# Node blocks of 126 nodes, with the edge attributes in the two free rows, in a graph network kernel

**Trace summary.** How to read it: one execution, slowest core, us unless ns; L and a number is a source line. 1 busy time by engine, 2 the same in 40 slices (tenths; PEclk the granted TensorE clock), 3 DMA queues, 4 the chain that set the end, 5 groups by cost and what they waited for, 6 DMA issues and landing times. The chain is left out here.

```text
span 6476.5 us, 112764 instructions
## 1 busy us (share of the span) xinstructions
PE 4962.1 (77%) x28202; PEld 3616.4 (56%) x28559; DVE 4612.1 (71%) x17132; ACT 3308.1 (51%) x8567; POOL 3157.0 (49%) x3441
## 2 busy tenths in 40 slices
PE   4999999957777877784777777778377666667799
PEld 2444446835555655562656555556255555555588
DVE  8999993446777777775777677777477777777721
ACT  5888882025555555542555555555255555555520
POOL 2444446625555555532555555563255555555400
PEclk9999999979999999997999999999699999999999
DMA  2233347834444444422444444442233333333264
GB/s 57 62 90 103 114 119 262 308 96 99 105 103 106 105 106 106 107 64 64 104 102 105 104 102 105 105 107 66 65 98 100 101 101 102 101 100 101 74 161 115
DMA packets 606518, 695.46 MB, mean 107 GB/s; under 512 B 243043, under 2 KB 512656, under 8 KB 599802
## 3 DMA queue, kind: packets, MB, share of 16 engines
q0 software_dynamic: 128832, 362.75, 22.4%
q1 hardware_dynamic: 477370, 329.75, 18.5%
HBM read 589.91 MB, written 102.19 MB: 107 GB/s over the span
## 5 line engine op out<-in xcount | busy, mean ns | idle before, releaser
L982 POOL DMA_INDIRECT gath<-table,src_col x880 | 845.4, 961 | 892.0 <-issue 623.6
L982 POOL DMA_INDIRECT h<-table,src_col x880 | 840.7, 955 | 584.4 <-issue 584.4
L1121 PE MATMUL psum<-xr 128*128 x3520 | 1040.5, 398 | 36.1 <-ACT xr L1083 18.8
L1070 ACT CAST rows<-psum 128x128 bf16<-128x128 f32 x440 | 116.7, 265 | 1200.9 <-remote 762.6
L705 DVE SCALAR_TENSOR_TENSOR xr<-xr,gath,psum 128x259 f32<-128x259 f32 x1440 | 685.8, 476 | 27.1 <-PE psum L689 5.7
L1206 POOL DMA_INDIRECT gath<-table,src_col x440 | 423.3, 962 | 498.6 <-issue 335.1
L1121 PEld LDWEIGHTS psum<-xr 128*128 128x128 f32 x3520 | 550.5, 197 | 203.0 <-issue 54.3
L1007 DVE TENSOR_REDUCE seen<-psum 128x1 f32<-128x512 f32 x440 | 303.6, 690 | 496.2 <-PE psum L1132 357.4
L1001 DVE SCALAR_TENSOR_TENSOR zs<-zs,mean 128x256 f32<-128x256 f32 x1760 | 649.6, 423 | 0.0
L1206 POOL DMA_INDIRECT h<-table,src_col x440 | 421.9, 959 | 298.8 <-issue 298.8
L1122 PE MATMUL psum<-We,eaT 128*128 128x256 bf16 x1760 | 489.4, 278 | 0.0
(11 more groups left out here) (330 smaller groups left out, 11867.1 us busy)
## 6 DMA issues: line engine op xcount, KB each, us to landing
locrow<-g_locb SPq DMA_DIRECT2D x660, 128.0 KB
pairs<-xr SPq DMA_DIRECT2D x640, 115.5 KB
xr<-pairs SPq DMA_DIRECT2D x13, 1716.0 KB
gath<-table,src_col POOLq DMA_INDIRECT x1320
h<-table,src_col POOLq DMA_INDIRECT x1320
xr<-pairs SPq DMA_DIRECT2D x25, 832.0 KB
acc<-pairs SPq DMA_DIRECT2D x12, 1716.0 KB
xr<-pairs SPq DMA_DIRECT2D x13, 1584.0 KB
```

Source lines behind the costliest of these rows:

```text
L982: pool.indirect_dma_start(m.gath[r][:, j, :], None, table, bass.IndirectOffsetOnAxis(m.src_col[r][:, j:j + 1], 0)).then_inc(gathered[r], 16)
L1121: nc.tensor.matmul(zb[q][:, j, :], m.hot[r][:, j, :], blk(m.xr, b, 0, D), start=True, stop=False)
```

**Old kernel.**

- time, median of 3 (lowest, highest): 5435.96 us (5432.42, 5442.14)
- span of the profiled execution (no other time is kept of it): 6476.5 us
- TensorE, VectorE, ScalarE, GpSimd busy: 77%, 71%, 51%, 49%
- list of steps and matrices, 162 to 810 us: PE, DVE busy: 606.2 of 648, 633.2 of 648 us
- first GATv2 loop, 2018 to 2068 us: PE, DVE, ACT, POOL busy: 38.3, 36.6, 27.1, 29.1 of 50 us
- part of the GAT loop, 4700 to 5900 us: PE, DVE, ACT, POOL busy: 834, 931, 644, 687 of 1200 us
- GATv2, the four f32 tiles of the weighted sum: 2008.26 to 2010.00 us, 1.74 us
- the granted TensorE clock, mean: 0.948

**Computes.**

```python
h = relu(_layernorm(x)); x = x + segment_sum(edge_weight[:, None] * h[src], dst, N)

def _gatv2(x, src, dst, eattr, Wl, Wr, We, att, b, n):        # two of them, with self loops, batch norm, prelu
    xj = (x @ Wl)[src]
    h = leaky_relu(xj + (x @ Wr)[dst] + eattr @ We, 0.2)      # eattr: 2 numbers an edge, We: 2 x 256
    logits = h @ att
    ex = exp(logits - segment_max(logits, dst, n)[dst])
    return segment_sum(xj * (ex / segment_sum(ex, dst, n)[dst])[:, None], dst, n) + b

# GAT with 4 heads: logits from a_src[src] + a_dst[dst] only, the same softmax and sum
# GCN: sums of x with coefficients deg**-0.5, then relu(agg @ W.T + b)
```

**Change tried.** Blocks hold 126 nodes (`BR`) in 128 rows; there are still 25 blocks and 220 groups. Rows 126 and 127 of `xr` hold the two rows of `We` in f32, rows 126 and 127 of each one-hot matrix the two attributes of the edges, loaded from DRAM in f32. The bf16 parts of both, their staging, and the second matmul of `mix` are gone. Blocks of nodes are found with a multiplication by 1/126 and a rounding instead of a shift by 7. The table of blocks that the loops read into registers has rows of 20 words, one for 10 groups. In the split into bf16 parts, one-input instructions (copies, casts) become two-input ones, and the order of VectorE's stages changes. A semaphore increment on GpSimd goes.

```diff
+BR = P - 2
+TAB_BACK, TAB_ROW = 8, 20
...
@@ blocks_on
+        back = n - U if n > U else n if isinstance(turn, int) and turn == TURNS else 0
-            m.tab[0:1, bass.ds(first, n)], ...
+            m.tab[0:1, bass.ds(turn * TAB_ROW + TAB_BACK - back, n)], ...
@@ constants
-            for c in (1, 2):
-                for q in range(KE // 2):
-                    sp.dma_start(we_rep[c][2 * q:2 * q + 2, :], a[f"L1_gnn_We{c}"]).then_inc(replicated, 16)
...
-            dve.wait_ge(replicated, 16 * KE)
-            (eight instructions that split We into three parts)
@@ step_list
-                link(nc.vector.tensor_scalar(high, src, 7, None, ALU.logical_shift_right))
-                link(nc.vector.scalar_tensor_tensor(src.bitcast(F32), high, float(P), src, ALU.mult, ALU.subtract))
-                link(nc.vector.scalar_tensor_tensor(dst.bitcast(F32), dst, float(NB), high, ALU.mult, ALU.add))
+                link(nc.vector.tensor_scalar(blocks, ends, 1.0 / BR, HALF_LESS, ALU.mult, ALU.subtract))
+                link(nc.vector.tensor_scalar(blocks, blocks, ROUND, None, ALU.add))
+                link(nc.vector.tensor_scalar(blocks, blocks, ROUND, None, ALU.subtract))
+                nc.vector.scalar_tensor_tensor(src.bitcast(F32), src_block, float(BR), src, ALU.mult, ALU.subtract)
+                link(nc.vector.scalar_tensor_tensor(dst.bitcast(F32), dst, float(NB), src_block, ALU.mult, ALU.add))
+                link(nc.vector.scalar_tensor_tensor(dst.bitcast(F32), dst_block, float((P - BR) * NB), dst.bitcast(F32),
+                                                    ALU.mult, ALU.add))
@@ build_matrices, on SyncE and TensorE
-                sp.wait_ge(done, steps)
+                sp.wait_ge(done, steps & STEP_BITS)
@@ gatv2_loop
+                after(sp, hi_made, t, R)
-                sp.dma_start(m.eaT[r][0:KE, :], m.g_eaT[bass.ds(t, 1), :, :].rearrange("a k n -> (a k) n")
+                sp.dma_start(m.hot[r][BR:P, :, :], m.g_ea[bass.ds(t, 1), :, :].rearrange("a k (j e) -> (a k) j e", j=T)
-                pool.sem_inc(begun, 1)
...
             def high_part(t, u, turn, b):
-                dve.wait_ge(logits, t + 1)
+                dve.wait_ge(dotted, t + 1)
-                nc.vector.tensor_copy(hi, m.lg[:, 0:T]).then_inc(hi_made, 1)
+                nc.vector.tensor_tensor(hi, m.dots[:, :], m.lin[u % R][:, :], ALU.add).then_inc(hi_made, 1)
...
             def middle_part(t, u, turn, b):
-                dve.wait_ge(rest_made, t + 1)
-                nc.vector.tensor_copy(md, m.rest[:, 0:T]).then_inc(mid_made, 1)
+                dve.wait_ge(hi_made, t + 1)
+                nc.vector.tensor_tensor(md, m.lg[:, 0:T], hi, ALU.subtract).then_inc(mid_made, 1)
...
-                    nc.tensor.matmul(zb[q][:, j, :], m.hot[r][:, j, :], blk(m.xr, b, 0, D), start=True, stop=False)
-                    mm = nc.tensor.matmul(zb[q][:, j, :], m.eaT[r][:, e], m.We12[c][:, :], start=False, stop=True)
+                    mm = nc.tensor.matmul(zb[q][:, j, :], m.hot[r][:, j, :], blk(m.xr, b, 0, D), start=True, stop=True)
@@ gat_loop
-                nc.vector.tensor_copy(three_parts[u % 2][0], lgs[u % RG]).then_inc(hi_made, 1)
+                nc.vector.scalar_tensor_tensor(three_parts[u % 2][0], m.e4[:, :], SLOPE, m.e4[:, :], ALU.mult,
+                                               ALU.max).then_inc(hi_made, 1)
...
-                nc.vector.tensor_copy(blk(m.top, b, 0, H), kept).then_inc(top_set, 1)
+                new_hi, new_md, _ = top_parts_of[u % 2]
+                nc.vector.tensor_tensor(blk(m.top, b, 0, H), new_hi, new_md, ALU.add).then_inc(top_set, 1)
@@ gatv2_nodes
+            sp.dma_start(m.xr[BR:P, 0:NB, 0:D], mid(a[f"L1_gnn_We{c}"], NB)).then_inc(weights, 16)
+            sp.wait_ge(weights, 16)
...
+            nc.vector.memset(m.off_all[:, :], -BIG).then_inc(filled, 1)
```

More of the change, by code:

```diff
@@ L24 @@
 NP = NB * P
+BR = P - 2
+HALF_LESS = 0.5 - 0.5 / BR
+ROUND = 1.5 * 2.0 ** 23
 D = 256
@@ L43 @@
 EPS = 1e-5
-WE_PARTS = [(0, 6), (6, 10), (10, 12)]
-KE = 12
 CHUNKS = 5
@@ L61 @@
 STAGED = -(-STEPS // P) * P
+STEP_BITS = 8191
 HELD = SU
@@ L134, in load @@
     def load(first, n, turn):
+        back = n - U if n > U else n if isinstance(turn, int) and turn == TURNS else 0
         _, values = nc.values_load_multi_w_load_instructions(
-            m.tab[0:1, bass.ds(first, n)], engines=[engine], min_val=0, max_val=NB,
+            m.tab[0:1, bass.ds(turn * TAB_ROW + TAB_BACK - back, n)], engines=[engine], min_val=0, max_val=NB,
             skip_runtime_bounds_check_because="the list of groups has blocks 0 to NB only")
@@ L178 @@
     pass
[L181 to L186, removed]
 def constants(nc, m, a):
@@ L238, in _ @@
                     nc.vector.memset(m.adst3[:, :, :], 0.0),
[L239 to L242, removed]
+                    nc.vector.memset(m.parts[:, :], 0.0)):
                 ins.then_inc(step, 1)
@@ L250, in _ @@
             dve.wait_ge(step, count)
-            nc.vector.tensor_copy(m.mean_w[:, 1, :], m.real[:, 0:1].to_broadcast([P, P])).then_inc(step, 1)
+            for q in (0, 1):
+                nc.vector.tensor_copy(m.mean_w[:, q, :], m.real[:, q:q + 1].to_broadcast([P, P])).then_inc(step, 1)
             nc.vector.tensor_copy(m.tilesel[:, :, :], last(m.of_tile[:, :], P)).then_inc(step, 1)
             nc.vector.tensor_copy(m.edgesel[:, :, :], last(m.of_edge[:, :], P)).then_inc(step, 1)
-            dve.wait_ge(replicated, 16 * KE)
[L256 to L265, removed]
 LN_HALVES = [(0, NB // 2 + 2), (NB // 2 + 2, NB)]
@@ L376, in step_list @@
         loaded, step, spread, w_known = (st.sem(k) for k in ("loaded", "step", "spread", "w_known"))
-        stacked, group_ends, group_spread, listed, picked, laid = (
-            st.sem(k) for k in ("stacked", "group_ends", "group_spread", "listed", "picked", "laid"))
+        group_ends, group_spread, listed, picked, laid = (
+            st.sem(k) for k in ("group_ends", "group_spread", "listed", "picked", "laid"))
         ln_stats, ln_step, ln_root, ln_normed = (st.sem(k) for k in ("ln_stats", "ln_step", "ln_root", "ln_normed"))
-        we_part = we_staging(m)[2]
         sb, ps = m.list, m.ps[7]
@@ L419, in _ @@
             sp.wait_ge(laid, 16 * 2)
-            sp.dma_start(m.tab[0:1, 0:NG], m.block_of[0:NG].rearrange("(a g) -> a g", a=1)).then_inc(read, 16)
-            sp.wait_ge(read, 16 * 4)
-            sp.wait_ge(stacked, 16 * 2 * len(WE_PARTS))
+            by_turn = m.block_of[0:NG].rearrange("(a i u) -> a i u", a=1, u=U)
+            tab = m.tab[:, :].rearrange("a (i u) -> a i u", u=TAB_ROW)
+            sp.dma_start(tab[:, 0:TURNS, TAB_BACK:TAB_BACK + U], by_turn).then_inc(read, 16)
+            sp.dma_start(tab[:, 1:TURNS + 1, 0:TAB_BACK], by_turn[:, :, U - TAB_BACK:U]).then_inc(read, 16)
+            sp.wait_ge(read, 16 * 5)
         @block.gpsimd
@@ L432, in _ @@
         def _(pe):
-            pe.wait_ge(step, 5)
+            pe.wait_ge(step, 9)
             for j in range(7):
@@ L473, in _ @@
             f = t["ends_f"][:, :]
-            link(nc.vector.tensor_scalar(f, t["ends"][:, :], 1.0 / SUB, 0.4, ALU.mult, ALU.subtract))
+            link(nc.vector.tensor_scalar(f, t["ends"][:, :], 1.0 / BR, HALF_LESS, ALU.mult, ALU.subtract))
+            link(nc.vector.tensor_scalar(f, f, ROUND, None, ALU.add))
+            link(nc.vector.tensor_scalar(f, f, ROUND, 2.0, ALU.subtract, ALU.mult))
+            link(nc.vector.tensor_tensor(f, f, t["ends"][:, :], ALU.add))
+            link(nc.vector.tensor_scalar(f, f, 1.0 / SUB, 0.4, ALU.mult, ALU.subtract))
             link(nc.vector.tensor_scalar(f, f, 2.0 ** 23, None, ALU.add))
@@ L678, in multiply @@
                     for q in range(4):
-                        pe.wait_ge(stored[q], of[q])
+                        pe.wait_ge(stored[q], of[q] & STEP_BITS)
                 pe.wait_ge(carried, t4 + 1)
@@ L757, in list_room @@
     lin = {c: [lin_room[c - 1][:, hh * WIN:(hh + 1) * WIN] for hh in (0, 1)] for c in (1, 2)}
-    eab = [acc_rest[:, 3 * hh * WIN:3 * (hh + 1) * WIN].bitcast(BF16).rearrange("p (k n) -> p k n", k=6) for hh in (0, 1)]
+    eab = [acc_rest[:, 2 * hh * WIN:2 * (hh + 1) * WIN].rearrange("p (r n) -> p r n", r=2) for hh in (0, 1)]
     locb = m.gath_all[:, :, :, :].rearrange("p r j c -> p (r j c)")[:, NP:NP + WIN].bitcast(BF16).rearrange(
@@ L770, in spmm_dense @@
             st.sem(k) for k in ("counted", "extras", "degrees", "step", "root", "inverse"))
-        windows, local, linear, split = (st.sem(k) for k in ("windows", "local", "linear", "split"))
-        casts, rests, laid, weighed = (st.sem(k) for k in ("casts", "rests", "laid", "weighed"))
+        windows, local, linear, copied = (st.sem(k) for k in ("windows", "local", "linear", "copied"))
+        renaming, renamed, laid, weighed = (st.sem(k) for k in ("renaming", "renamed", "laid", "weighed"))
         part, lin, eab, locb = list_room(m)
@@ L778, in by_tile, with attribute @@
```

(78 more changed lines are left out.)

57 lines of the change are left out of this document (26 added, 31 removed).

**Predicted.** GpSimd's four gathers were to bound all three attention loops at about 5.03 us a group. From 5436 us, 35 less in GATv2, 15 less in GAT and 10 more for the step list gave 5396 us, range 5245 to 5440.

**Effect.** Change in run time: +0.34%.

The kernel after takes 5456.54 us (median of 6 runs, 5452.6 to 5458.0), the kernel before 5436.81 us (6 runs, 5432.42 to 5442.14). The ratio is 1.0034, with a 95% interval of 1.0023 to 1.0046: about 20 us slower, where 40 us less were forecast.

The account below looks back on a forecast made before the run.

Parts of the forecast that it names:

- The size of the freed work: GATv2 loops: about 0.43 us a group of bf16 matmuls goes from TensorE; TensorE and VectorE then need about 4.6 us.
- the 284 ns of a cast: VectorE in the loops: the 284 ns cast becomes a two-input instruction of about 165 ns.
- GpSimd sets the new period: Attention loops: four gathers at 1.25 us bound a group; about 5.03 against 5.11 us, 35 us less in GATv2.
- The 5.11: GATv2 loops before the change: the period of a group without the profile's excess of about 1.5 us.
- The 5.03: GATv2 loops after the change: the period of a group, set by four gathers issued every 1.25 us.
- The 0.30 us behind each gather: GpSimd's gaps: if an effect of profiling, GATv2 falls to about 4.65 us a group, the time to about 5250 us.
- 15 us were forecast: GAT loop: 220 groups get 0.07 us shorter each, from 5.14 us, with GpSimd's gathers setting the period.
- the three passes: List of steps: dividing by 126 adds three passes over 1024 elements for each of three parts, about 10 us.
- the dropped splitting: Weight splitting that the change drops: its saving about pays for the new fills, so no net term.
- A slower outcome: All three loops: GpSimd already sets their periods, nothing comes back, added passes and fills cost 15 us: 5451 us; slower 0.12.

**Why the prediction was wrong.**

**The main cause.** The kernel is 20 us slower and not 40 us faster because freeing TensorE in the GATv2 loops handed their pace to GpSimd's gathers, and at that pace one of the four gathers runs into VectorE's dot product in about four groups of five. TensorE used to set the period at a mean of 5.07 us a group; the gathers set it at 5.14. With the dot product's second input moved from SBUF to PSUM the kernel after took 5397.2 us, with no long gather and 5.00 us a group. The masked kernel before, which is the kernel before with the register masks of the matrices stage put in and GpSimd's increment left out, took 5448.0 us; with the four attribute matmuls a group left out of it as well it took 5469.4 us, slower with less work.

**The size of the freed work was right.** The prediction put 0.43 us a group on TensorE's bf16 matmuls and 4.6 us on what TensorE and VectorE then need. With three of the four gathers a group the kernel after took 5229.3 us at 4.62 us a group, the masked kernel before 5451.8 us at 5.07. One reading behind it was not: the 284 ns of a cast came from the stretched profile, and undisturbed it takes 185.

**The step that failed: GpSimd sets the new period, "about 5.03 against 5.11".** That four gathers would take over was right. Both numbers were off, and their difference has the other sign. The 5.11 came from sharing out the excess of a stretched profile; undisturbed, the loops of before run at 5.07, which is 4.99 in most groups and a pause of about 0.8 us once in ten. The 5.03 priced a gather at 1.25 us, as one takes that nothing disturbs at the head of the loop. In the kernel after, the mean of a gather in the loop is 0.98 us plus 0.30 until the next, because 19 to 20% of them begin while the dot product runs and take about 1.1 us. Without the collision the gathers would have set 5.00 us, and the kernel after took 5397.2 us, against the 5396 that were forecast: the collision, 59 us, is larger than the whole gain that was forecast. (That the two numbers are so near is partly luck, as other terms were off by about 10 us each way.) The Trainium skill, on the page SBUF — State Buffer, section "Who interferes with whom", says that a VectorE instruction with two SBUF inputs contends with a GpSimd instruction that reads SBUF, as its second input comes through a shared read interface. The traces agree: gathers beside the two-SBUF-input form take up to 1.19 us, beside the same instruction with one input in PSUM 0.946 us. The prediction took the gather's time as fixed. The 0.30 us behind each gather, which it suspected of being an effect of profiling, are real: the kernel after took 5452.6 to 5458.0 us in its other runs and 5457.8 us in the profiled one.

**Why it is worse after than before.** In before, TensorE's groups of 4.99 us and its pauses do not keep step with the gathers' 5.05, so the place of the dot product among the gathers changes, and 6% are long. In after, VectorE starts each group when its rows land (about 0.74 us of waiting, released by the gather's DMA), so the dot product starts at a fixed distance from the gathers, and the same one is hit in 77 to 82% of the groups. 0.14 us once a group, over 440 groups, is 62 us, and moving the input gave back 59. In before the few long gathers cost nothing, as leaving a quarter of the gathers out did not shorten it.

**GAT: right in sign, half in size, and for another reason.** 15 us were forecast with GpSimd as the bound, and a group of before was put at 5.14 us, a pause subtracted from one group. The loop went from 1207.4 us (masked kernel before) to 1178.4, which is 29 us, or from 5.31 to 5.19 us a group in its middle. With three gathers a group it stayed, at 1206.4 and 1181.7 us, so the gathers bound it neither before nor after. VectorE, busy for 686 of 700 us there in the kernel after, is the likely bound. Which of the edits there gave the 29 us is not shown, as no run separates the two-input instructions from the new order of VectorE's stages and the new table of blocks. Small instructions did get shorter. In the groups of instructions of the GAT loop, 4300 to 5000 us, the masked kernel before has a copy of 4 columns that takes 261 ns:

```profile
L1316 DVE COPY top<-new_rest 128x4 f32 x133 | 34.7, 261 | 0.0
...
L1266 DVE TENSOR_SCALAR depth<-here 128x16 f32<-128x16 f32 x133 | 24.8, 186 | 0.1
```

and the kernel after a two-input instruction of 154 ns in its place:

```profile
L1251 DVE SCALAR_TENSOR_TENSOR depth<-here 128x16 f32<-128x16 f32 x135 | 22.6, 167 | 0.1
...
L1305 DVE TENSOR_TENSOR top<-new 128x4 bf16 x135 | 20.7, 154 | 0.0
```

But VectorE's instructions overlap, and the durations of all of them together fell by 0.35 us a group while the group got 0.12 us shorter, so a shorter duration is not a gain of its own size. Over 900 us of each loop VectorE's idle time fell from 0.20 to 0.11 us a group, most of the 0.12. The copy of before varies from group to group (0.15 to 0.42 us), and its two-input successor hardly (0.14 to 0.18).

**The list of steps: about right.** 10 us were forecast for the three passes, with the dropped splitting to pay for the new fills. The list took 8.8 us more (78.8 to 87.6), the constants 4.8 less, and the nodes of the first GATv2 2.1 more, 6 us in sum.

**What was not in the sum.** Two waits in the building of the matrices, one on TensorE and one on SyncE, take their register value through a mask. The stage went from 941.5 to 951.9 us. With the masks put into the kernel before, and the increment left out, the stage took 950.8 us and the kernel 5448.0 against 5439.3 us. Of the 9.3 us about 6 are 0.13 us at each turn of TensorE's loop, where VectorE, which sets the pace of that stage, comes to wait, and 3 a single wait of TensorE for the landing of a late store. The line was in the diff and looked free.

**The sum.** From the trace of the masked kernel before to that of the kernel after the GATv2 loops are 34 us longer, the GAT loop 29 us shorter, the list and constants 4 us longer, the nodes of the first GATv2 2, the building of the matrices 1, and the stages between and behind the loops 6: 18 us, the difference of the two spans (5437.9 and 5456.1 us). The masks come on top, 9 us in the matrices and perhaps less over the kernel, as the stage behind them (spmm) was 5.4 us shorter with them. Run to run the masked kernel before varied from 5439.7 to 5452.4 us, and its profiled execution was the fastest, so these terms do not add up to the measured 20 us more closely than about 8 us.

A slower outcome had been named too, 5451 us, if GpSimd already set all three periods. The measured time lies near it by luck: TensorE, and not the gathers, set the GATv2 loops of before, and the loops gave nothing in sum only because 34 us more and 29 us less nearly cancel.

**What to carry to other kernels.**

When two engines need nearly the same time, work taken from one is worth only the distance to the other, here 0.02 us of 5.07 (0.07 if nothing had disturbed the gathers); measure it by taking work from the second (three gathers instead of four) before the first one's work is cut. When a consumer waits for its producer in each group, the two keep a fixed distance, as here in 77 to 82% of the groups: price the producer's instructions where they will then fall beside the consumer's, not where they are alone. And register arithmetic in front of a wait is not free in a stage that has no slack: here it was about 0.13 us at each of 44 turns.

**What the runs showed of the hardware that was not expected.**

In the GATv2 loops a gather of 128 rows from GpSimd took 0.946 us and 0.30 until the next, except when it began while VectorE ran an instruction with two SBUF inputs of 256 columns; then it took up to about 0.25 us longer, and never more than the rest of that one instruction. VectorE's instruction did not get longer (means of 421 to 426 ns in the kernels with collisions, 417 with the second input in PSUM, where there are none).

In the GAT loop of the kernel after gathers that begin beside other instructions with two SBUF inputs are long too. This one begins while the edges are weighted, 520 columns, and takes 1.41 us; the longest there takes 1.50:

```profile
4310.01 1.41 POOL L1188 DMA_INDIRECT h<-table,src_col  x1 [0.30 <-issue]
```

```profile
4309.91 0.68 DVE L1259 TENSOR_TENSOR gath<-gath,ex 128x520 f32<-128x520 f32 x1
```

Beside the rescaling of the sums (two SBUF inputs, 260 columns) the mean is 1.02 us, beside a one-input comparison of 512 bf16 columns 0.96 and at most 1.06, and beside the reductions of 1024 columns from PSUM 0.95.

The profiled execution of the kernel before spanned 6476.5 us, 19% over its timed runs, with about 1.5 us more to a group in each attention loop. The profile of the same kernel without GpSimd's increment and with the masks spanned 5437.9 us, and all later profiles, none of them with the increment, came out near their times. The two edits were not separated, so which of them ended the stretch stays open, and chance is not excluded by a single profile either; the increment, which stood once a group in exactly these loops, is the likelier, as the masks lie in a stage that was not stretched. A trace whose span is far above the timed runs has to be distrusted in the stages that are stretched, above all in its pauses.
